# Storing the edge counts target by chunk instead of chunk by target in a fused graph and mixture-of-experts kernel

## The chip, the cores and the metric

The kernel runs on one core of one Trainium2 chip. The metric is the device time of one execution in microseconds (us): the median of 3 runs, 3417.4 us before the change (3412.79 to 3418.47). One further execution was profiled; it took 3412.11 us, and all rows of the trace come from it.

## The reference, cut to what matters

There are 3125 nodes of 256 features and 100,000 edges (source, target, weight). Each of two layers adds to every node a graph term, a linear-attention term, and then passes it through a routed layer of 8 experts. The change touches only what serves the two graph terms:

```python
# layer 0: weighted sum over the incoming edges
gathered = support[edge_src] * edge_weight[:, None]
act_neighbor = jax.ops.segment_sum(gathered, edge_dst, num_segments=N_NODES)
# layer 1: unweighted sum, scaled by the degrees of both ends
out_deg = jax.ops.segment_sum(ones, src, num_segments=n)
in_deg = jax.ops.segment_sum(ones, dst, num_segments=n)
msg = (h * rsqrt(clip(out_deg, 1.0))[:, None])[src]
agg = jax.ops.segment_sum(msg, dst, num_segments=n)
agg = agg * rsqrt(clip(in_deg, 1.0))[:, None]
```

## The kernel before, in words

**Tiling.** The nodes are cut into NB = 25 blocks of B = 125 targets, and the sources into 25 chunks of 125. The edges of a target block become a dense adjacency matrix: on the 125 partitions stand the sources of a chunk, and for each chunk c and target d there is one number. Two such matrices are kept for each block: the weights (`adj`, f32, used at once by layer 0) and the plain counts of edges (`count_cur`, bf16, 25 x 128 numbers on each partition), in two buffers each, for even and odd blocks. `count_cur[0]` lies in the tile `count_a` and `count_cur[1]` in `w_qc`; `adj` lies in `w_adj`.

**Layer 0, one block.** VectorE makes one-hot matrices from the edge slots in four groups k (`onehots`, lines 1505 to 1509). TensorE multiplies them (`adjacency`, line 755), four target pairs at a time, into one of two PSUM banks, 16 times a block (q). After each, ScalarE (`keep_adjacency`, line 1126) copies 200 f32 values of the bank into `adj` (line 1137) and the 200 counts into `count_cur` (line 1138), and only then frees the bank (`adj_ps_free`), which TensorE's next step but one waits for. `aggregate(b)` (line 781) interleaves the adjacency of block b + 1 with the product of block b's adjacency with the features `xg`, then adds one tail tile (`tails`, line 1530, with a transfer by POOL), and closes with a "zero" product that signals `agg_full`. `keep_counts` (line 1146) then stores the counts to DRAM (781 KB), and `keep_aggregate` (line 1150) copies the sums out of PSUM, signals `agg_free`, without which TensorE doesn't open the next block, and stores them. Both stores are issued by ScalarE and share its queue.

**VectorE's order in layer 0.** It is written out by hand. For every block: `graph_ahead` makes the one-hots of groups 2 and 3 of block b + 1 and then `out_degrees(b)` (line 1518), one `tensor_reduce` over the whole count buffer; then `tails(b)`; then `onehots` for groups 0 and 1 of block b + 2. Blocks 0 to 8 run one after the other with nothing else. Blocks 9 to 24 run four to a step (`layer0`, lines 953, 1249 and 1806), each between stages of the node-wise work (turn and project, normalise, hidden layer, gates); in the first of the four, VectorE's signal `v_full` for the next stage stands behind `hots(0)`, that is, behind `out_degrees`, `tails` and the next one-hots. In the second ScalarE's square root (`root`), and in the fourth its exponential, stands between the two halves of `keep_adjacency`. At the end of each step `step_ready` (line 1177) makes ScalarE wait until the last store of sums has landed.

**Layer 1.** Nothing is built again. POOL loads the counts of block b + 2 (`counts_in`, line 578), casts those of block b + 1 from bf16 to f32 into `adj` (`adjacency_in`, line 582, the cast on line 587), and then, in the same `gather(1, b)`, issues the two transfers of block b's tail (lines 605 and 608), for which TensorE waits at the end of the block. Blocks 0 to 5 run one after the other, the others between stages of the attention and the feed-forward layer.

Of the kernel before, what the change touches and what calls it, by code (L numbers as in the profile page):

```python
# [21 lines left out]
BF16 = mybir.dt.bfloat16  # L22
I32 = mybir.dt.int32
ALU = mybir.AluOpType
ACT = mybir.ActivationFunctionType
AX = mybir.AxisListType

N, E, D = 3125, 100000, 256
B = 125
NB = N // B  # L30
# [4 lines left out]
QJ = 4  # L35
# [29 lines left out]
ds = bass.ds  # L65


def take(eng, sem, n=1):

    eng.wait_ge(sem, n)  # L70
    eng.sem_clear(sem)  # L71
# [19 lines left out]
def program(nc, a, out):  # L91
    ctx = ExitStack()
    with ctx:
        def sb(name, shape, dt=F32):
            return ctx.enter_context(nc.sbuf_tensor(name, shape, dt))

        def sem(name):
            return ctx.enter_context(nc.semaphore(name))
# [58 lines left out]
        count_a = sb("count_a", [128, NB * 64])  # L157
# [27 lines left out]
        adj = [w_adj[0:B, NB * 128 * i:NB * 128 * (i + 1)].rearrange("p (c d) -> p c d", c=NB) for i in range(2)]  # L185
# [6 lines left out]
        w2m = w_x[:, :].rearrange("p (j n) -> p j n", j=JF)  # L192
        w_qc = sb("w_qc", [128, NB * 64])
        wqkv1 = w_qc[:, 0:KC * 3 * D].rearrange("p (c n) -> p c n", c=KC)
        count_cur = [t[0:B, :].bitcast(BF16).rearrange("p (c d) -> p c d", c=NB) for t in (count_a, w_qc)]
        wn = sb("wn", [128, KC, D])
        wo = sb("wo", [128, KC, D])
        kvo = sb("kvo", [128, KC, D])
# [15 lines left out]
        def cut(at, n, parts=B):  # L214
            return arena[0:parts, at:at + n]
# [25 lines left out]
        deg_all = cut(17800, NB * HW).rearrange("p (b n) -> p b n", b=NB)  # L241
# [47 lines left out]
        counts_copied = sem("counts_copied")  # L289
# [226 lines left out]
        def _(pool):  # L516
            chain = Chain(pool, pool_s)
# [43 lines left out]
            for g in range(NS):  # L561
                for i in range(G):
                    b = G * g + i
# [14 lines left out]
            def counts_in(b):  # L578

                pool.dma_start(flat(count_cur[b % 2]), counts[b * B:b * B + B, :]).then_inc(count_in[b % 2], 16)  # L580

            def adjacency_in(b):

                pool.wait_ge(count_in[b % 2], 16 * (b // 2 + 1))
                if b >= 2:
                    take(pool, adj_used[b % 2])
                pool.tensor_copy(adj[b % 2], count_cur[b % 2]).then_inc(counts_copied, 1)
                take(pool, counts_copied)
                pool.sem_inc(adj_in[b % 2], 1)
                if b + 2 < NB:  # L590
                    counts_in(b + 2)
# [500 lines left out]
        def _(act):  # L1092
            chain = Chain(act, act_s)
# [32 lines left out]
            def keep_adjacency(par, groups=ALL, new=False):  # L1126

                wide = lambda t, g: t.rearrange("p c (h j) -> p j h c", h=2)[:, QJ * g:QJ * g + QJ, :, :]
                if groups[0] == 0 and not new:
                    take(act, count_stored[par], 16)  # L1130
                    take(act, count_used[par])
                for k in groups:
                    for q in range(GJ // QJ):
                        g = k * (GJ // QJ) + q
                        take(act, adj_ps_full[q % 2])
                        ps = ps_adj[q % 2][0:B, 0:2 * HW * QJ].rearrange("p (j k h c) -> p j k h c", j=QJ, k=2, h=2)
                        act.activation(wide(adj[par], g), ps[:, :, 0, :, :], ACT.Copy)  # L1137
                        last = act.activation(wide(count_cur[par], g), ps[:, :, 1, :, :], ACT.Copy)  # L1138
                        if g < 15:
                            last.then_inc(adj_ps_free[q % 2], 1)  # L1140
                if groups[-1] == GR - 1:
                    chain(last)
                    act.sem_inc(adj_ps_free[1], 1)
                    act.sem_inc(count_full[par], 1)
# [71 lines left out]
            for s in range(NS):  # L1216
# [3 lines left out]
                for i in range(G):  # L1220
                    act.activation(row_b[:, i, 0:D], row_b[:, i, 0:D], ACT.Square, accum_out=st[:, 0, i:i + 1])
                    last = act.activation(row_b[:, i, D:2 * D], row_b[:, i, D:2 * D], ACT.Square,
                                          accum_out=st[:, 1, i:i + 1])
                chain(last)
                for i in range(G):
                    last = act.activation(row_b[:, i, 2 * D:3 * D], row_b[:, i, 0:D], ACT.Square,
                                          accum_out=st[:, 2, i:i + 1])
# [129 lines left out]
        def _(dve):  # L1357
            chain = Chain(dve, dve_s)
# [65 lines left out]
            with dve.Fori(0, NS) as s:  # L1424
                for i in range(G):
                    last = dve.bn_stats(bn6[:, i, :], flat(x_big[:, ds(s * G + i, 1), :]))
                chain(last)
                for i in range(G):
                    last = dve.bn_aggr(mv[:, i, :], bn6[:, i, :])
# [4 lines left out]
                for i in range(G):  # L1434
                    rows_i = flat(x_big[:, ds(s * G + i, 1), :])
                    last = ts(rows_i, rows_i, mv[:, i, 0:1], rs[:, i:i + 1], ALU.subtract, ALU.mult)
# [81 lines left out]
            def out_degrees(b, par):  # L1518

                take(dve, count_full[par])  # L1520
                chain(dve.tensor_reduce(deg_all[:, ds(b, 1), NB:].rearrange("p b n -> p (b n)"), count_cur[par], AX.X, ALU.add))
                dve.sem_inc(count_used[par], 1)
                chain.restart()

# [179 lines left out]
            for c in range(KC):  # L1704
                last = ts(kvf[:, D * c:D * c + D], ps_kv[:, D * c:D * c + D], st2[:, c:c + 1], 1.0 / math.sqrt(N),
                          ALU.mult, ALU.mult)
# [225 lines left out]
            for h in range(4):  # L1932
                p = slice(DH * h, DH * h + DH)
                kv = ps_kv[p, 0:258].rearrange("p (c n) -> p c n", c=KC)
                dve.tensor_copy(kvd[p, :, DH * h:DH * h + DH], kv[:, :, DH * h:DH * h + DH])
                last = dve.tensor_copy(kvd[p, :, 128 + h:129 + h], kv[:, :, 128:129])
# [144 lines left out]
```

## Time and profile before

| what | value |
|---|---|
| median of 3 runs | 3417.4 us |
| the profiled execution, its own time | 3412.11 us |
| its span, first to last instruction | 3410.5 us |
| mean granted TensorE clock | 0.838 |
| TensorE products busy | 2484.1 us (73%) |
| VectorE busy | 1166.1 us (34%) |
| ScalarE busy | 1083.1 us (32%) |
| POOL busy | 587.4 us (17%) |

Shares are of the whole span, which holds stages with different limits; the graph part of layer 0 runs from about 459 to 1584 us and the one of layer 1 from about 2180 to 2968 us. A group of rows is read as: line, engine, operation, output <- input, shapes, count | busy us, mean ns of one | idle of the engine just before them and what ended it.

### The profile page before, as it was taken

Reading aid. Unit: us, or ns where it says so; the run is one execution under the profiler, and the core shown is the slowest. Engines: PE = TensorE matmul, PEld = TensorE weight load, DVE = VectorE, ACT = ScalarE, POOL = GpSimd, SP = SyncE. Lnnn points to the kernel's source line nnn. Section 1 sums busy time; section 2 is a strip of 40 time slices with the busy share of each in tenths; the row PEclk is TensorE's granted clock in tenths of the full one; section 3 lists DMA queues with packets and bytes.
Section 4 is the critical chain, followed back from the end, with each engine's and each line's share of the span. In section 5 each row is a group of like instructions: output and inputs, shape, how many; then the busy total and the mean of one; then the engine's idle time right before and its main releaser. Section 6 shows DMA issues by size and latency. Waiting matters only on the chain.

```text
span 3410.5 us, 39172 instructions
## 1 busy us (share of the span) xinstructions
PE 2484.1 (73%) x11905; PEld 1986.4 (58%) x11906; DVE 1166.1 (34%) x2489; ACT 1083.1 (32%) x1985; POOL 587.4 (17%) x482
## 2 busy tenths in 40 slices
PE   0455579987967869787489926588787877853887
PEld 0223368876756757666378814366565655642776
DVE  3233357765253544532100043202333233221111
ACT  2312157775544445542133321001111111111222
POOL 1222001010010010102112100131212121212544
PEclk9777669999879789897689968798788878776999
DMA  3222011111011010112322132321212112023443
GB/s 109 72 91 80 34 41 41 40 47 39 27 43 37 24 56 28 42 37 82 94 77 74 53 116 100 88 65 33 70 42 73 51 52 62 25 73 87 82 93 63
DMA packets 168994, 208.46 MB, mean 61 GB/s; under 512 B 59830, under 2 KB 137399, under 8 KB 168860
## 3 DMA queue, kind: packets, MB, share of 16 engines
q0 software_dynamic: 75168, 89.11, 11.3%
q1 hardware_dynamic: 80342, 88.80, 8.1%
q10 hardware_dynamic: 13350, 28.87, 2.4%
q8 instruction: 71, 1.16, 0.1%
q14 instruction: 63, 0.52, 0.0%
HBM read 114.91 MB, written 93.74 MB: 61 GB/s over the span
## 4 chain that ended last, share of the span: by engine, by line
PE 57%; DMA 15%; another core or an unknown queue 14%; DVE 4%; SPq 3%; ACT 3%; issue 3%; ACTq 0%; DVEq 0%; POOL 0%; POOLq 0%
PE bank L708 53%; DMA agg_rows<-agg_t 8%; PE bank L714 4%; DMA arena<-agg_rows 3%; DMA counts<-count_a 1%; SPq L478 1%; ACT t L1099 1%; SPq L395 1%; SPq L471 1%; DMA rows_b<-arena 0%; SPq L476 0%; DMA out_rows<-arena,ids_cur 0%; DVE arena L1824 0%; DMA w_qc<-counts 0%
## 5 line engine op out<-in xcount | busy, mean ns | idle before, releaser
L708 PE MATMUL bank<-xg,w_adj 125*125 125x256 f32 (+1 forms) x2500 | 664.6, 405 | 10.7 <-POOLq L71 10.7
L708 PE MATMUL bank<-arena,row_hot 128*125 128x100 f32 x3200 | 448.8, 289 | 115.3 <-remote 70.9
L708 PEld LDWEIGHTS bank<-arena,row_hot 128*125 128x125 f32 x3200 | 443.5, 206 | 152.0 <-issue 130.5
L708 PEld LDWEIGHTS bank<-xg,w_adj 125*125 125x125 f32 x2500 | 463.8, 198 | 77.0 <-issue 11.9
L714 PE MATMUL bank<-ident,arena 125*128 125x125 f32 x700 | 158.4, 351 | 409.2 <-remote 307.0
L714 PEld LDWEIGHTS bank<-ident,arena 125*128 125x128 f32 x700 | 95.8, 174 | 469.3 <-issue 464.6
L708 PE MATMUL bank<-t,w_h 128*128 128x250 f32 (+1 forms) x1184 | 329.6, 432 | 16.2 <-remote 10.6
L1137 ACT ACTIVATE w_adj<-bank 125x200 f32<-125x200 f32 x400 | 213.3, 533 | 334.7 <-PE bank L708 324.8
L1505 DVE TENSOR_TENSOR row_hot<-iota_all,arena 128x2000 f32<-128x2000 f32 x100 | 223.9, 2239 | 270.2 <-PE bank L708 263.9
L708 PEld LDWEIGHTS bank<-t,w_h 128*128 128x128 f32 x1184 | 232.4, 202 | 110.4 <-issue 58.7
L708 PE MATMUL bank<-w_adj,arena 128*125 128x256 f32 x1024 | 241.8, 394 | 0.0
L1138 ACT ACTIVATE count_a<-bank 125x200 bf16<-125x200 f32 x208 | 227.6, 1094 | 5.6 <-issue 5.6
L708 PEld LDWEIGHTS bank<-w_adj,arena 128*125 128x125 f32 x1024 | 197.6, 197 | 30.5
L1138 ACT ACTIVATE w_qc<-bank 125x200 bf16<-125x200 f32 x192 | 210.0, 1094 | 0.0
L1099 ACT ACTIVATE t<-bank 128x250 f32<-128x250 f32 (+1 forms) x225 | 90.9, 404 | 245.0 <-PE bank L714 237.9
L637 POOL DMA_INDIRECT out_rows<-arena,ids_cur x60 | 119.8, 1996 | 150.1 <-DVEq L1791 126.7
L655 POOL DMA_INDIRECT sorted_in<-arena,pos_cur x75 | 89.4, 1191 | 229.0 <-DVEq L1747 188.7
L1118 ACT ACTIVATE arena<-bank,b_col 128x375 f32<-128x375 f32 (+1 forms) x160 | 83.0, 522 | 118.0 <-PE bank L708 118.0
L608 POOL DMA_INDIRECT xg<-feat,edge_tail x50 | 72.4, 1448 | 276.5 <-DMA edge_tail<-in_edges 234.5
L1158 ACT ACTIVATE agg_t<-bank 125x256 f32<-125x256 f32 (+1 forms) x50 | 19.1, 383 | 315.5 <-DMA agg_rows<-agg_t 282.3
L575 POOL DMA_DIRECT2D arena<-slots x25 | 14.6, 586 | 580.7 <-DVEq L1515 412.0
L1789 DVE TENSOR_TENSOR arena<-bank,be 125x256 f32<-125x256 f32 x94 | 39.9, 425 | 213.1 <-PE bank L708 212.9
(312 smaller groups left out, 2989.7 us busy)
## 6 DMA issues: line engine op xcount, KB each, us to landing
sorted_in<-pad_rows POOLq DMA_DIRECT2D x16, 878.4 KB, 16.8
arena<-sorted_in SPq DMA_DIRECT2D x49, 251.0 KB
counts<-count_a ACTq DMA_DIRECT2D x13, 781.2 KB
count_a<-counts POOLq DMA_DIRECT2D x13, 781.2 KB, 7.7
counts<-w_qc ACTq DMA_DIRECT2D x12, 781.2 KB
w_qc<-counts POOLq DMA_DIRECT2D x12, 781.2 KB, 6.1
arena<-rows_b SPq DMA_DIRECT2D x5, 1875.0 KB
w_adj<-in_L_ffn_Wd POOLq DMA_DIRECT2D x8, 1024.0 KB
```

The costliest lines, as they stand in the source:

```text
L395: sp.dma_start(x_big[:, 5 * i:5 * i + 5, :], xv[:, 5 * i:5 * i + 5, :]).then_inc(l_x, 16)
L608: pool.indirect_dma_start(xg[:, NB, 0:D], None, feat, bass.IndirectOffsetOnAxis(ap=idx_tail[:, 0:1], axis=0)).then_inc(tail_full, 16)
L637: pool.indirect_dma_start(out, rows_of, y_out[:, i, :], None, bounds_check=N - 1, oob_is_err=False, compute_op=ALU.add).then_inc(y_landed[ ...
L655: pool.indirect_dma_start(sorted_in, bass.IndirectOffsetOnAxis(ap=pos_cur[:, k, i:i + 1], axis=0), src[:, i, :], None).then_inc(scattered, 16)
L708: return pe.matmul(o, w, r, start=first, stop=last, skip_group_check=not check)
L714: return pe.transpose(ps[:, at:at + n], src, ident[0:n, 0:n])
L1099: chain(act.activation(t4[:, 0:n, B * i:B * i + B], ps_t[i % 2][:, 0:n * B].rearrange("p (k n) -> p k n", k=n), ACT.Copy))
L1118: last = act.activation(ht[:, slot + j, lo:hi], ps_h[half][:, 0:hi - lo], func, bias=b(j))
L1137: act.activation(wide(adj[par], g), ps[:, :, 0, :, :], ACT.Copy)
L1138: last = act.activation(wide(count_cur[par], g), ps[:, :, 1, :, :], ACT.Copy)
L1505: tt(row_hot[:, k % 2, :, :], iota_all[:, :].unsqueeze(1).to_broadcast([128, GJ, B]), src[1].to_broadcast([128, GJ, B]), ALU.is_equal)
L1789: chain(tt(y_out[:, i, :], ps_y[i][0:B, 0:D], be[:, e % 2, :], ALU.add))
```

## The change

`count_cur` is seen as target by chunk, so that the 25 chunks of one target are neighbours (50 bytes), and targets lie 50 bytes apart. ScalarE's write on line 1138 now covers runs of 25 neighbouring bf16 values; before, each value lay 256 bytes from the last one. VectorE's reduce (line 1521), which sums over the targets, and POOL's cast (line 587), which fills the unchanged chunk-by-target `adj`, now step 50 bytes from one value to the next, where they read neighbours before. The stores and loads through DRAM stay flat copies of 6400 bytes for each partition. Nothing else changes: the same instructions in the same order, the same semaphores, the same bytes.

```diff
-        count_cur = [t[0:B, :].bitcast(BF16).rearrange("p (c d) -> p c d", c=NB) for t in (count_a, w_qc)]
+        count_cur = [t[0:B, :].bitcast(BF16).rearrange("p (d c) -> p d c", c=NB) for t in (count_a, w_qc)]
...
-                pool.tensor_copy(adj[b % 2], count_cur[b % 2]).then_inc(counts_copied, 1)
+                pool.tensor_copy(adj[b % 2], count_cur[b % 2].rearrange("p d c -> p c d")).then_inc(counts_copied, 1)
...
-                        last = act.activation(wide(count_cur[par], g), ps[:, :, 1, :, :], ACT.Copy)
+                        kept = count_cur[par].rearrange("p (h j) c -> p j h c", h=2)[:, QJ * g:QJ * g + QJ, :, :]
+                        last = act.activation(kept, ps[:, :, 1, :, :], ACT.Copy)
...
-                chain(dve.tensor_reduce(deg_all[:, ds(b, 1), NB:].rearrange("p b n -> p (b n)"), count_cur[par], AX.X, ALU.add))
+                chain(dve.tensor_reduce(deg_all[:, ds(b, 1), NB:].rearrange("p b n -> p (b n)"), count_cur[par].rearrange("p d c -> p c d"), AX.X, ALU.add))
```

## Rows read from the trace of the kernel before

**Rows 1.** Groups of instructions by line, ScalarE, whole span.
```profile
L1138 ACT ACTIVATE count_a<-bank 125x200 bf16<-125x200 f32 x208 | 227.6, 1094 | 5.6 <-issue 5.6
L1137 ACT ACTIVATE w_adj<-bank 125x200 f32<-125x200 f32 x400 | 213.3, 533 | 334.7 <-PE bank L708 324.8 <-remote 9.0
...
L1171 ACT ACTIVATE arena<-bank 128x192 f32<-128x192 f32 x25 | 8.3, 332 | 79.4 <-PE bank L708 74.5 <-DMA slots<-arena 5.0
```
**Rows 2.** TensorE's waits from 485 to 1590 us: us in total, times, longest.
```profile
PE bank L708 <- remote: 76.2, 13, 10.1
PE bank L708 <- ACT count_a L1138: 41.8, 11, 12.6
...
PE bank L708 <- ACT w_qc L1138: 2.5, 7, 0.4
```
**Rows 3.** Timeline of blocks of layer 0: openings and ends; a wait for the bank.
```profile
605.02 0.29 PE L708 MATMUL bank<-zero_r,zero_w 1*128 1x285 bf16 x1
...
605.14 0.27 ACTq L1148 DMA_DIRECT2D counts<-count_a  x1
...
605.71 0.19 ACT L1157 ACTIVATE arena<-bank 125x25 f32 x1 [0.91 <-DMA agg_rows<-agg_t]
...
606.37 0.29 PE L708 MATMUL bank<-zero_r,zero_w 1*128 1x285 bf16 x1 [1.06 <-ACTq L1159]
...
606.62 1.11 PE L708 MATMUL bank<-arena,row_hot 128*125 128x100 f32 x8
...
636.46 0.29 PE L708 MATMUL bank<-zero_r,zero_w 1*128 1x285 bf16 x1 [1.05 <-ACTq L1159]
...
665.46 0.29 PE L708 MATMUL bank<-zero_r,zero_w 1*128 1x285 bf16 x1 [1.06 <-ACTq L1159]
...
697.53 1.11 PE L708 MATMUL bank<-arena,row_hot 128*125 128x100 f32 x8 [0.36 <-ACT count_a L1138]
```
**Rows 4.** Timeline of VectorE over the end of the same block.
```profile
595.08 3.49 DVE L1521 TENSOR_REDUCE arena<-w_qc 125x3200 bf16 x1 [0.58 <-remote]
...
605.14 0.99 DVE L1509 TENSOR_TENSOR arena<-arena 128x800 f32<-128x800 f32 x1
```
**Rows 5.** Groups by line and shape, VectorE, whole span.
```profile
L1572 DVE TENSOR_REDUCE first_f<-w_adj 125x25 f32<-125x3125 f32 x1 | 3.4, 3408 | 0.0
...
L1911 DVE TENSOR_REDUCE inv_out<-arena 125x25 f32<-125x1250 f32 x1 | 2.5, 2464 | 0.2 <-DVE pos_cur L1746 0.2
...
L1599 DVE CAST arena<-arena 125x320 bf16<-125x320 f32 x5 | 2.4, 487 | 0.2
```
**Rows 6.** Busy us of PE, PEld, DVE, ACT and POOL (x instructions) in stretches, then granted clock, DMA share, GB/s.
```profile
605.00:635.00 30.00, 28.94 (x189) 25.94 (x188) 21.81 (x27) 22.58 (x34) 2.41 (x3) 0.94 0.12 39
665.00:694.00 29.00, 27.58 (x188) 24.60 (x188) 21.97 (x27) 22.57 (x35) 2.41 (x4) 1.00 0.12 40
```
**Rows 7.** Timeline in the first step of four blocks: VectorE and TensorE.
```profile
795.05 0.99 DVE L1509 TENSOR_TENSOR arena<-arena 128x800 f32<-128x800 f32 x1
795.49 2.88 PE L714 MATMUL bank<-ident,arena 125*128 125x125 f32 x13 [4.33 <-remote]
...
835.22 1.16 PE L708 MATMUL bank<-arena,row_hot 128*125 128x100 f32 x4 [9.14 <-remote]
```
**Rows 8.** The chain that ended last, behind the last block of layer 0.
```profile
1583.87 19.52 another core or an unknown queue
```
**Rows 9.** Timeline of POOL and TensorE in layer 1.
```profile
2179.88 13.76 PE L708 MATMUL bank<-xg,w_adj 125*125 125x257 f32 x50 [10.66 <-POOLq L71]
...
2208.59 1.22 PE L708 MATMUL bank<-xg,oh_tail 125*125 125x257 f32 x2 [14.84 <-DMA xg<-feat,edge_tail]
...
2225.05 2.85 POOL L587 CAST w_adj<-w_qc 125x3200 f32<-125x3200 bf16 x1 [5.41 <-PE bank L708]
...
2239.86 1.22 PE L708 MATMUL bank<-xg,oh_tail 125*125 125x257 f32 x2 [1.93 <-DMA xg<-feat,edge_tail]
...
2271.71 0.70 PE L708 MATMUL bank<-xg,oh_tail 125*125 125x257 f32 x2 [2.78 <-DMA xg<-feat,edge_tail]
```

## The prediction

> **What bounds the kernel now.** I read the groups by line for the price of the changed instructions, then TensorE's waits in layer 0, then timelines of single blocks to see who ends each wait, and last the same for layer 1.
>
> The 400 writes of counts (208 into one buffer, 192 into the other) take 1.094 us each, 437.6 us in all; the f32 write of the same 200 values takes 0.533 us, and a write of 192 neighbouring f32 values 0.332 us [rows 1]. So there is much to save on ScalarE. But TensorE is the engine that works through the block. Its waits that end with a count write sum to 44.3 us over 18 times [rows 2]. Of these, 14 are of 0.36 us, one near the start of a block, when TensorE wants the first bank back (the last line of [rows 3]): 5.0 us. The other four, one at the start of each step of four blocks, hold 39.3 us, the longest 12.6; there ScalarE itself had waited for the stores in its queue. A larger sum, 76.2 us in 13 waits [rows 2], ends with a "remote" signal, by the code VectorE's.
>
> At the end of a plain block TensorE's closing product starts at 605.02; ScalarE issues the store of the counts at 605.14 and copies the sums out from 605.71, TensorE opens the next block at 606.37 and wants the new one-hots at 606.62 [rows 3]. VectorE comes to that point only just in time: from the reduce of 3.49 us at 595.08 it goes without a pause through the tail to the one-hots of group 0, which end at 605.14 + 0.99 = 606.13 [rows 4]. With 0.1 us for the signal the slack is 0.4 us. Whatever makes the reduce longer by more than that is paid by TensorE.
>
> **What the change does, part by part.**
>
> *ScalarE's write* gets cheaper. The bounds are 1.09 us (a bf16 write stays as slow) and 0.34 us (the 192-value row, scaled to 200). I take 0.5 us, near the f32 write with its gaps [rows 1], since the runs of 25 are still broken by jumps and the write stands right behind that of line 1137: 0.6 us saved each, 240 us of busy time. On the path only this counts:
> - The 14 waits of 0.36 us. Six of them are in plain blocks, where I price the whole block below; eight remain: 2.9 us.
> - The four long waits end one pair of copies after ScalarE is let go: 4 x 0.6 = 2.4 us. ScalarE is let go when the store of sums has landed behind the store of counts, which is issued 0.6 us earlier: again 2.4 us.
> - ScalarE's root stands behind eight pairs; VectorE's norm and the next one-hots follow it, and TensorE gets them at 835.22 after 9.14 us [rows 7]. Four such places, and three with the exponential: 7 x 0.6 = 4.2 us.
> - The copy of the sums, at 605.71, starts 0.4 us behind the end of the closing product (605.02 + 0.29), and the issue of the store, 0.27 us, lies between [rows 3]. With the store issued earlier, 0.2 us of it goes (bounds: nothing and 0.27). It counts where VectorE isn't last, at the end of each step's second block: 0.8 us.
>
> Sum: 12.7 us gained.
>
> *VectorE's reduce* reads with a step of 50 bytes. The trace has one reduce that steps too, by 100 bytes, line 1911: 1250 values in 2.464 us. A reduce of 3125 neighbours takes 3.408 us [rows 5], as do the present ones (1.04 ns a value and 0.15 us on top). At that rate line 1911 would take 1.46 us; the step costs 0.81 ns a value. For 3200 values that is 2.6 us, and the reduce goes from 3.49 to 6.1 us. Bounds: nothing, and this 2.6 us; line 1911 is the same operation on the same engine and so the nearest row, and I take it. The one row with two-byte values that step is a write, line 1138, with 3.8 ns a value on top; I don't take it for a bound of a read, but keep a small chance that a read pays so.
> - Blocks 0 to 7 end as above: 2.6 - 0.4 = 2.2 us each, 17.6 us, and the 0.2 us of ScalarE is lost in it. After block 8 ScalarE waits for its stores anyway.
> - In the first block of each step `v_full` stands behind the reduce: TensorE waits 4.33 us until 795.49, just when VectorE has issued its last one-hot at 795.05 [rows 7]. Nothing covers it: 4 x 2.6 = 10.4 us.
> - Behind the second, third and fourth block of a step TensorE has the hidden layer, the gates or ScalarE's wait for the stores before it wants the next one-hots; these cover 2.6 us: nothing. If they didn't, it would be 12 x 2.6 = 31 us more, which I hold for excluded.
> - The last reduce lies beside the 19.5 us in which the chain waits for the transfer of the sums [rows 8]: nothing.
> - The longer gap also costs clock. Of the eight plain blocks two ran at 0.94 instead of 1.00; from opening to opening they took 30.1 us (606.37 to 636.46) instead of 29.0 (636.46 to 665.46), behind gaps of the same 1.06 us [rows 3, 6]. With gaps of over 3 us I expect it in the other six too: 6 x 1.1 = 6.6 us.
>
> Sum: 34.6 us lost.
>
> *POOL's cast* takes 2.85 us for 3200 values and then reads with the same step [rows 9]. No row of POOL steps. Bounds: nothing, and what VectorE pays, 2.6 us; I take 2.6 us, the only row of a stepping read. It is on the path at the start of layer 1, where TensorE waits 10.66 us for POOL, and in the tails of blocks 0, 2 and 4, where it waits 14.84, 1.93 and 2.78 us for a transfer that POOL issues behind the cast [rows 9]. Four times 2.6: 10.4 us. Blocks 1, 3 and 5 show no wait for the tail. Later the node-wise stages lie between cast and use; in each main step one cast stands behind ten scatters and may come late, but TensorE waits there for VectorE's norm right behind, which covers it.
>
> On this price the Trainium skill has a rule that differs: "GPSIMD Engine Reference", section "Performance pitfalls for Q7 kernels", says that a read of SBUF with a byte step above 8 costs about half as much again for each element. An estimate by it is 1.4 us a cast, and the sum would be 4.8 us smaller. No run here shows it yet.
>
> *Stores and loads* move the same bytes in the same pieces; nothing.
>
> **The sum.** 34.6 + 10.4 - 12.7 = +32.3 us. Against the profiled execution's own 3412.1 us (span 3410.5 and 1.6 us around it) this gives 3444.4 us. The median of the runs is 5.3 us above that execution, so I put 3417.4 + 32.3 = 3449.7, say 3449 us.
>
> **The rivals.**
> 1. *Stepping costs a read nothing at 50 bytes and two-byte values.* Then only ScalarE's gains stay, all 14 waits and the eight plain block ends with them: 5.0 + 2.4 + 2.4 + 4.2 + 0.8 + 8 x 0.2 = 16.4 us, 3401 us. For it: no row shows this very read. Against it: line 1911. It decides the sign at the block end, where a reduce longer by less than 0.4 us is free. Chance 0.14.
> 2. *A read pays half.* 1.3 us a reduce and a cast: 8 x 0.9 + 4 x 1.3 + 3.3 of clock + 4 x 1.3 - 12.7 = +8.2 us, 3426 us. Chance 0.12.
> 3. *ScalarE's write gets no cheaper,* because a bf16 write is slow in itself and the change doesn't do what it says: +45.0 us, 3462 us. For it: both slow groups are the only bf16 writes of ScalarE. Against it: VectorE writes 320 neighbouring bf16 values in 0.487 us, 1.05 ns each [rows 5], no more than its f32 work. Chance 0.07.
> 4. *A stepping read of two-byte values costs what the write did,* 3200 x 3.8 ns = 12.2 us a reduce and a cast: 8 x 11.8 + 4 x 12.2 + 6.6 + 4 x 12.2 - 12.7 = +186 us, 3603 us. Chance 0.04.
>
> The forecast has 0.63; its own range is 3432 to 3466 us, from the cast at nothing and the clock as it is to the cast at twice the step's price.
>
> **How the numbers follow.** The range 3410 to 3475 us takes in the forecast, rival 2 and rival 3 and leaves out 0.18. A measurement of this kernel can tell about 0.2%, 6.8 us, from no change. Faster by more: rival 1 and a little of rival 2, 0.16. Within: the lower part of rival 2 and of the forecast, 0.08. Slower: the rest, 0.76.
>
> **What would show it.** Line 1138 at about 0.5 us; line 1521 at about 6.1 us; line 587 at about 5.4 us. The 14 waits for a count write gone. In plain blocks a period of some 32 us instead of 29, with TensorE's first product after the opening held by VectorE, and a lower clock behind it; the wait before 795.49 at 6.9 us. In layer 1 the tail waits of blocks 0, 2 and 4 longer by as much as the cast. The prediction is wrong if line 1521 stays below 3.9 us, if the plain period doesn't grow although the reduce does, or if the layer-0 part ends earlier than before.

## The result, and the profile after

The changed kernel takes 3450.5 us (median of 4 runs, 3448.65 to 3453.61) beside 3415.1 us for the kernel before on the same chip (3408.39 to 3418.47): ratio 1.0107, 95% interval 1.0089 to 1.0125, slower by some 36 us. The profiled execution took 3453.6 us, its span 3452.0.

First the prices, from the groups of instructions by line of the changed kernel (one line was added, so line 1138 is now 1139 and 1521 is 1522):

```profile
L1137 ACT ACTIVATE w_adj<-bank 125x200 f32<-125x200 f32 x400 | 207.7, 519 | 588.1 <-PE bank L708 579.7 <-remote 8.3
...
L1139 ACT ACTIVATE count_a<-bank 125x200 bf16<-125x200 f32 x208 | 78.5, 377 | 6.0 <-issue 6.0
L1522 DVE TENSOR_REDUCE arena<-count_a 125x3200 bf16 (+1 forms) x13 | 74.7, 5748 | 6.9 <-remote 6.9
...
L587 POOL CAST w_adj<-count_a 125x3200 f32<-125x3200 bf16 x13 | 74.6, 5740 | 56.2 <-PE bank L708 56.2
```

ScalarE's write fell from 1.094 to 0.377 us [rows 1], VectorE's reduce rose from 3.49 [rows 4] to 5.75 us, POOL's cast from 2.85 [rows 9] to 5.74 us. All three instructions changed as the edit suggests; what remains is what each was worth to the path.

To see where, I take from the timelines when TensorE opens each block (its "zero" product of 285 columns) and subtract the same of the kernel before. Only the stretch named "last step, experts, first cast" ends otherwise, with the closing product of layer 1's block 0, behind the first two casts and that block's tail. This is my own table, of the profiled execution of every kernel that ran; us against the kernel before in each stretch:

```
                     to the    block 0   blocks   4 steps   last step,  layer 1:  steps of
                     first     with its  1 to 8   of        experts,    blocks 1  layer 1   rest
kernel               opening   adjacency (plain)  layer 0   first cast  to 6
(before, us)          454.2      64.0     234.2     815.3     642.0      110.9     691.9    397.9
after                  -1.6     -10.7     +29.0      -9.3      +4.6       +7.5     +19.1     +2.9
write_alone            -3.3     -11.2      -7.8     -13.0      +1.3       -1.4      -1.7     +3.0
vector_steps           -4.8     -11.1     +29.5      -8.3      -0.2       -2.1      -1.3     -2.3
pool_steps             -2.1     -11.1      -7.9     -12.8      +2.9       +5.6     +19.1     +4.5
reads_alone            -5.9      -0.6     +31.0     +17.8      +4.6       +6.0     +17.8     -1.5
reduce_early           -5.0      -9.2      -6.2      +9.6      +5.1       +5.7     +17.9     +0.7
tail_first             -3.9     -10.9     +28.9      -9.3      -6.1       -1.5     +18.4     +5.0
both_moves             -4.7      -8.5      -7.9     +20.2      -7.5       -1.3     +19.3     +6.9
before_moves           -4.3      -5.5      -0.1     +10.7      -7.3       -9.3      -4.6     -0.6
moves_where_free       -3.7      -8.6      -7.9      -4.8      -8.6       -1.6     +12.0     +3.4
cast_writes_across     -7.1     -10.9     +28.9      -7.4      +6.8       +6.7     +15.7     +5.9
short_runs             -4.8     -11.6      -7.9     -13.3      +1.1       -2.0      -0.9     +2.6
short_runs_moved       -0.6     -11.2      -7.9     -13.0      -5.4      -11.9      -6.4     +8.8
```

The first and the last column hold the same work in nearly every kernel and are still up to 9 us away from the kernel before: that is how much a single execution tells there. The columns between them that no edit touches mostly repeat within 1 to 2 us, but not always: reduce_early and both_moves do the same work in the steps of layer 0 and stand 10.6 us apart there (+9.6 and +20.2), with granted clocks of 0.861 and 0.849. A profiled execution is also up to 9 us away from its kernel's median (short_runs_moved 3364.6 and 3355.8 us). For the changed kernel the table reads: 10.7 won in block 0, 29.0 lost in the plain blocks, 9.3 won in the steps of layer 0, about 31 lost from the first cast to the end of layer 1's steps.

**The plain blocks.** Timeline of TensorE at an opening of the changed kernel:

```profile
604.93 0.29 PE L708 MATMUL bank<-zero_r,zero_w 1*128 1x285 bf16 x1 [0.96 <-ACTq L1160]
606.90 3.39 PE L708 MATMUL bank<-arena,row_hot 128*125 128x100 f32 x16 [1.68 <-remote]
```

Before, the first product of a block came 0.25 us behind the opening (606.37 to 606.62, [rows 3]). Now it waits 1.68 us for a signal that the profile calls remote, and the same 16 products then take 3.39 us; at full clock they take 1.98. VectorE's timeline beside it:

```profile
593.32 5.75 DVE L1522 TENSOR_REDUCE arena<-w_qc 125x3200 bf16 x1 [0.58 <-remote]
...
605.63 0.99 DVE L1510 TENSOR_TENSOR arena<-arena 128x800 f32<-128x800 f32 x1
```

The last one-hot of group 0 is ready at 606.62, 1.7 us after the opening. The windows of these blocks show the clock that goes with it (busy us of PE, PEld, DVE, ACT and POOL, then granted clock, DMA share, GB/s):

```profile
571.00:605.00 34.00, 30.88 (x189) 27.68 (x189) 24.54 (x28) 11.64 (x35) 2.74 (x4) 0.90 0.11 36
605.00:637.00 32.00, 29.20 (x189) 26.12 (x189) 24.11 (x27) 11.56 (x34) 2.35 (x4) 0.95 0.11 36
637.00:670.00 33.00, 30.40 (x188) 27.26 (x188) 23.94 (x27) 11.54 (x34) 2.21 (x4) 0.90 0.11 34
```

**Block 0** has no adjacency to hide behind: TensorE makes four groups on its own. Timelines of TensorE of the kernel before and of the changed one:

```profile
458.78 7.42 PE L708 MATMUL bank<-arena,row_hot 128*125 128x100 f32 x32 [4.17 <-remote]
...
466.25 7.36 PE L708 MATMUL bank<-arena,row_hot 128*125 128x100 f32 x32
```
```profile
457.17 6.94 PE L708 MATMUL bank<-arena,row_hot 128*125 128x100 f32 x32 [4.17 <-remote]
...
464.14 4.13 PE L708 MATMUL bank<-arena,row_hot 128*125 128x100 f32 x32
```

Before, TensorE stayed at 1.2 GHz until 492; now it is granted 2.4 GHz from about 464.

**The step of layer 0.** The prediction expected the wait before 795.49, of 4.33 us, at 6.9:

```profile
806.81 0.29 PE L708 MATMUL bank<-zero_r,zero_w 1*128 1x285 bf16 x1
813.15 5.09 PE L714 MATMUL bank<-ident,arena 125*128 125x125 f32 x20 [6.05 <-remote]
```

It is 6.05 us, 1.7 more than before, and 0.6 us more went ahead of it, where the last products waited for the tail's one-hots (the closing product comes 2.27 us behind the "zero" product of 16 columns, and came 1.71 us behind it before): the 2.3 us of the reduce are all paid here.

**Layer 1.** TensorE waited before its first block and for three tails (timeline):

```profile
2191.59 14.19 PE L708 MATMUL bank<-xg,w_adj 125*125 125x257 f32 x50 [13.52 <-POOLq L71]
...
2220.55 1.22 PE L708 MATMUL bank<-xg,oh_tail 125*125 125x257 f32 x2 [14.66 <-DMA xg<-feat,edge_tail]
...
2254.91 1.22 PE L708 MATMUL bank<-xg,oh_tail 125*125 125x257 f32 x2 [4.72 <-DMA xg<-feat,edge_tail]
...
2290.13 1.22 PE L708 MATMUL bank<-xg,oh_tail 125*125 125x257 f32 x2 [5.69 <-DMA xg<-feat,edge_tail]
```

Against [rows 9] that is +2.86, -0.18, +2.79 and +2.91 us: three of the four named places pay the cast's whole 2.9 us. The surprise is behind them, in the steps. TensorE's waits there (line waited for: us in total, times, longest), first of the kernel before, then of the changed one:

```profile
PE bank L714 <- remote: 67.9, 9, 9.4
PE bank L708 <- DVE oh_tail L1554: 32.0, 5, 7.8
```
```profile
PE bank L714 <- remote: 79.5, 12, 9.4
PE bank L708 <- DVE oh_tail L1555: 43.5, 5, 10.6
```

Each grew by 11.5 us. The second is four waits of 7.7 to 7.8 us that became 10.6 (the fifth, of 1.0 us, stayed). It is charged to VectorE's one-hot of the tail, but the tail isn't late: POOL issued its transfer at 2400.62, and it lands 4.2 us later. VectorE is late, because a small operation ahead of the one-hot (line 1995, on 5 values; line 1994 before the change) meets a cast. The timeline of VectorE before, and those of POOL, VectorE and TensorE of the changed kernel:

```profile
2394.90 2.40 DVE L1994 TENSOR_SCALAR sd<-arena 125x5 f32<-125x5 f32 x1 [0.34 <-DMA arena<-agg_rows]
```
```profile
2400.62 1.25 POOL L608 DMA_INDIRECT xg<-feat,edge_tail  x1 [7.07 <-issue]
2413.82 5.74 POOL L587 CAST w_adj<-count_a 125x3200 f32<-125x3200 bf16 x1 [11.95 <-PE bank L708]
2414.33 5.26 DVE L1995 TENSOR_SCALAR sd<-arena 125x5 f32<-125x5 f32 x1 [0.34 <-DMA arena<-agg_rows]
...
2424.21 1.22 PE L708 MATMUL bank<-xg,oh_tail 125*125 125x257 f32 x2 [10.62 <-DVE oh_tail L1555]
```

The operation takes 0.17 us where no cast runs. Here it ends 0.03 us after the cast, at 2419.59 behind 2419.56, and so it did before (2397.30 behind 2397.27). It is 2.86 us longer, and TensorE's wait 2.83.

The first has the same cause, in two other places. Line 1745 is a VectorE operation on 40 values, the first of those that compute positions in the experts' lists (line 1744 before the change). Timelines of POOL and VectorE, before and after:

```profile
2445.69 2.85 POOL L587 CAST w_adj<-w_qc 125x3200 f32<-125x3200 bf16 x1 [34.02 <-PE bank L708]
2447.75 0.84 DVE L1744 TENSOR_TENSOR lt<-lt,lg 125x40 f32<-125x40 f32 x1
```
```profile
2468.32 5.77 POOL L587 CAST w_adj<-w_qc 125x3200 f32<-125x3200 bf16 x1 [34.57 <-PE bank L708]
...
2470.38 3.77 DVE L1745 TENSOR_TENSOR lt<-lt,lg 125x40 f32<-125x40 f32 x1
```

An operation that takes 0.20 us elsewhere ends, both times, 0.05 to 0.06 us after the cast: 2448.59 behind 2448.54, and 2474.15 behind 2474.09. It is held as long as the cast runs. That happens in each of four steps (3.71 to 3.77 us instead of 0.84), 4 x 2.9 = 11.7 us; TensorE shows three new waits of 1.4 to 1.7 us behind it and one that grew by 2.9, 7.4 us in all. The other 4.1 us are in three waits behind line 1977, the addition of a bias, which the longer cast of the next block now meets. It took 1.49 us each time before the change. Source view, duration min/median/max in ns:

```profile
L1977 DVE TENSOR_TENSOR arena<-arena,bias x5: 1492/2474/3428, 2340.9 to 2993.8; 125x1280 f32<-125x1280 f32 x5
```

For lines 1745 and 1977, which have two inputs in SBUF, this agrees with the Trainium skill, "SBUF — State Buffer", section "Who interferes with whom": VectorE and GpSimd share one pair of ports, which the one that comes first holds for its whole instruction, and a VectorE operation with two SBUF inputs needs it while a GpSimd operation reads SBUF. Line 1995 has one input and is held in the trace all the same.

### The profile page after: what moved, and what is told of

It reads as the page before. It is cut to its first block, busy times and chain, and to the rows that moved or that the text cites. A ratio compares the mean times of both kernels' runs of the same rounds, so it can differ in the third digit from the quotient of the medians.

```text
span 3452.0 us, 39172 instructions
## 1 busy us (share of the span) xinstructions
PE 2493.5 (72%) x11905; PEld 1990.6 (58%) x11906; DVE 1249.8 (36%) x2489; ACT 807.0 (23%) x1985; POOL 653.1 (19%) x482
## 4 chain that ended last, share of the span: by engine, by line
PE 56%; DMA 15%; another core or an unknown queue 15%; DVE 4%; SPq 3%; ACT 2%; issue 2%; ACTq 0%; DVEq 0%; POOL 0%; POOLq 0%
PE bank L708 52%; DMA agg_rows<-agg_t 9%; PE bank L714 4%; DMA arena<-agg_rows 3%; DMA counts<-count_a 1%; SPq L478 1%; ACT t L1099 1%; DVE sd L1995 1%; SPq L395 1%; SPq L471 1%; DMA rows_b<-arena 0%; DMA out_rows<-arena,ids_cur 0%; SPq L476 0%; DVE arena L1825 0%
## 5 line engine op out<-in xcount | busy, mean ns | idle before, releaser
L637 POOL DMA_INDIRECT out_rows<-arena,ids_cur x60 | 119.7, 1995 | 150.7 <-DVEq L1792 126.6
L587 POOL CAST w_adj<-w_qc 125x3200 f32<-125x3200 bf16 x12 | 69.1, 5761 | 292.1 <-PE bank L708 289.3
L708 PE MATMUL bank<-t,w_adj 128*128 128x250 f32 x480 | 108.9, 381 | 1.0 <-ACTq L1190 1.0
L1510 DVE TENSOR_TENSOR arena<-arena 128x800 f32<-128x800 f32 x100 | 99.3, 993 | 3.5
```

What stands on the lines that cost most here:

```text
L587: pool.tensor_copy(adj[b % 2], count_cur[b % 2].rearrange("p d c -> p c d")).then_inc(counts_copied, 1)
L637: pool.indirect_dma_start(out, rows_of, y_out[:, i, :], None, bounds_check=N - 1, oob_is_err=False, compute_op=ALU.add).then_inc(y_landed[ ...
L708: return pe.matmul(o, w, r, start=first, stop=last, skip_group_check=not check)
L1510: last = tt(col_hot[k % 2][:, :, 0:HW], col_hot[k % 2][:, :, HW:], src[2].to_broadcast([128, GJ, HW]), ALU.mult)
```

## The experiments

### Taking the parts asunder

```diff
-... count_cur[par].rearrange("p d c -> p c d"), AX.X ...
+... count_cur[par].rearrange("p d c -> p (d c)").rearrange("p (c d) -> p c d", c=NB), AX.X ...
```

This is the edit to the reduce of the changed kernel. write_alone has it there and, alike, in POOL's cast; vector_steps has it in the cast alone, pool_steps in the reduce alone. reads_alone is the kernel before with the inverse: both reads step through a buffer that is written as of old. write_alone, vector_steps and reads_alone so return other values; the last column of the table, with the second layer's experts, moves no more for them (+3.0, -2.3, -1.5) than for kernels with the right values.

> The changed layout, but VectorE's reduce and POOL's cast read the same buffers as neighbours (the degrees and the adjacency of layer 1 are of permuted counts; left out is only the stepping). My theory, that all of the loss comes from the two stepping reads: line 1522 back at 3.49 us, line 587 at 2.85 us, plain blocks at 28.5 to 29 us from opening to opening, and 3388 us in all (3378 to 3402), as the changed kernel's 3451 less 29 for the eight plain blocks, 9 for the steps of layer 0 and some 28 for layer 1. By the prediction's own terms it is 3401 us. Rival, that the plain blocks grow because TensorE runs at the lower clock more often in the changed kernel for another reason than VectorE: they stay at 31 us or more, and the time stays above 3415 us.

> As the changed kernel, but POOL's cast reads neighbours (layer 1's adjacency is of permuted counts). My theory: layer 0 exactly as in the changed kernel (plain blocks 32 to 33.6 us, last reduce starting near 1592), layer 1 as before the change; 3451 less 28 to 31 = 3421 us (3414 to 3428). By the prediction's terms (34.6 for VectorE, 10.4 for POOL) it would be 3451 less 10 = 3440 us.

> As the changed kernel, but VectorE's reduce reads neighbours (the out-degrees are sums of permuted counts). My theory: plain blocks at 28.5 to 29 us, layer 1 slower by some 30 us than before the change: 3451 less 38 = 3413 us (3404 to 3420). By the prediction's terms 3451 less 35 = 3416 us, with only 10 of it in layer 1. If the loss in layer 1 is not the cast's but a later arrival of layer 0's output, then layer 1 is as short as before and the time is near 3390 us.

> The kernel before, with ScalarE's write as slow as it was, but the reduce and the cast read with a step of 50 bytes (they sum and cast permuted counts). My theory, that a slow write and a slow read add up: 3415 plus 38 (VectorE) plus 30 (POOL) = 3483 us (3470 to 3495). Rival, that ScalarE's 1.09 us writes leave slack in which the longer reduce hides: 3455 us or less.

Measured, on one chip, with 3410.4 us for the kernel before: write_alone 3376.9 us (ratio 0.9906, 0.9888 to 0.9924), vector_steps 3417.6 (1.0024, 1.0013 to 1.0035), pool_steps 3405.2 (0.9981, 0.9969 to 0.9993), reads_alone 3488.6 (1.0243, 1.0218 to 1.0268).

With medians, the write alone is worth -33.5 us, VectorE's reads +40.7 us on top of it, POOL's +28.2 us. The sum, +35.4 us, is what the whole change cost. The intervals are 4 to 6 us to either side, so the parts add up within that, and the closer agreement is chance. Each was mis-sized: I had 12.7, 34.6 and 10.4. My theory's 3388 us for write_alone was too high by 11 us (below the range's lower end of 3378 by one), the others lie inside theirs. The terms of the prediction give each of the three too high (3401, 3440, 3416). The rival for the plain blocks falls: with reads of neighbours they run at full clock throughout. Windows of write_alone:

```profile
505.00:533.00 28.00, 27.03 (x188) 24.40 (x187) 21.54 (x27) 11.53 (x34) 3.24 (x3) 1.00 0.12 40
533.00:561.00 28.00, 27.05 (x187) 24.41 (x187) 21.63 (x27) 11.55 (x34) 3.13 (x3) 1.00 0.13 41
```

A plain block takes 28.3 us in it (29.3 before, 32.9 after). The 4.6 us between 28.3 and 32.9 are twice what the reduce grew by. Some 1.7 us is the later one-hots; the larger part, 2.8 us on average over the eight blocks, is clock, and the rows show how much: in the block from 571.28 the products behind the gap took 3.68, 1.10, 1.84 and 1.37 us where a block at full clock has 1.98, 0.62, 1.01 and 1.05, so 3.3 us; in the block from 604.93 (0.95 in its window) 1.7 us.

reads_alone refutes its rival: a slow write hides none of the reads. In the steps of layer 0 it is even worse than the sum (+17.8 where -9.3 + 13.0 = +3.7 stands for the reads with the new write). Of these 17.8 us 14 are clock (granted 0.850 in this stretch, 0.864 before), so one execution can't tell whether the parts add up there.

### Is it the place of the reduce, and of the cast?

```diff
 def graph_ahead(half, par, b):
-    onehots(half, par, HI)
     out_degrees(b, 1 - par)
+    onehots(half, par, HI)
```
```diff
 def gather(layer, b, feat, before):
     ...
-    if layer == 1 and b + 1 < NB:
-        adjacency_in(b + 1)
     ...
     with pool.Fori(0, n) as c:
         ...
+    if layer == 1 and b + 1 < NB:
+        adjacency_in(b + 1)
```

reduce_early is the changed kernel with the first edit, tail_first with the second (the cast comes behind the loop that loads the tail), both_moves with both; before_moves is the kernel before with both.

> The changed kernel, with the reduce of a block moved ahead of the one-hots of the groups 2 and 3 of the next one, into the 4.7 us in which VectorE waits for TensorE to hand back group 0. The output stays the reference's. If what a block pays is the place of the reduce just before the tail and the one-hots of group 0, the plain blocks fall from 32 to 33.6 us to 29 us or less, and with the four places in the steps it saves 30 to 42 us: 3415 us (3405 to 3422). Rival, that VectorE has no room for 5.76 us anywhere in a block and only moves the wait to group 2: plain blocks stay above 31 us, and the time above 3437 us.

> The changed kernel, with the tail's loads issued by POOL ahead of the cast for the next block instead of behind it, in layer 1. The output stays the reference's. If layer 1 pays for the cast because the tail's transfer is queued behind it, the cast goes off the path but for the first one: layer 1 gets shorter by at least 27 us, and more where the wait of 7.8 us for the tail was there before the change as well: 3405 us (3385 to 3424). Rival, that TensorE waits for the cast itself (the adjacency of the next block), which now comes 4 us later: no gain, 3445 us or more.

> The changed kernel with both moves. They lie in different layers, so the gains add: the sum of reduce_early and tail_first, near 3370 us (3350 to 3390). If it is above 3390 us, one of the two moves does not hold beside the other.

> The kernel before the change, with both moves and the old layout. If the reads were the whole reason of the loss and are now hidden, the cheaper write of ScalarE shows at last: this kernel is slower than both_moves by some 10 to 30 us. If ScalarE's write was never worth anything to TensorE, the two are equal within 5 us, or this one is the faster.

Measured, with 3411.1 us for the kernel before: reduce_early 3437.2 us (1.0074, 1.0050 to 1.0097), tail_first 3432.8 (1.0060, 1.0042 to 1.0078), both_moves 3423.8 (1.0029, 1.0012 to 1.0046), before_moves 3399.4 (0.9956, 0.9939 to 0.9973). All four totals missed: each kernel won where I had looked and lost where I had not. That before_moves is faster than both_moves, by 24 us, is no sign of a worthless write: write_alone has shown its worth, and both_moves still pays for the stepping reads in the steps of layer 1 (+19.3 against -4.6). In those of layer 0 it stands at +20.2 against +10.7, but 9.7 us of that are clock, and reduce_early has +9.6 with the same work.

*reduce_early* settles the plain blocks: -6.2 us against before, instead of +29.0. The reduce still takes 5.76 us, but now lies beside products of TensorE. Its timeline at an opening, TensorE and VectorE:

```profile
532.42 0.29 PE L708 MATMUL bank<-zero_r,zero_w 1*128 1x285 bf16 x1 [0.97 <-ACTq L1160]
...
532.68 1.98 PE L708 MATMUL bank<-arena,row_hot 128*125 128x100 f32 x16
...
533.75 5.75 DVE L1522 TENSOR_REDUCE arena<-count_a 125x3200 bf16 x1
...
539.83 2.24 DVE L1506 TENSOR_TENSOR row_hot<-iota_all,arena 128x2000 f32<-128x2000 f32 x1 [0.34 <-remote]
```

No wait at the opening, and full clock. In the steps of layer 0 the same move costs 19 us (+9.6 instead of -9.3): where TensorE waits for the second half of the one-hots right behind VectorE's norm, the reduce now stands between. That wait, 9.35 us in the changed kernel, is here:

```profile
929.17 2.00 PE L708 MATMUL bank<-arena,row_hot 128*125 128x100 f32 x8 [15.38 <-remote]
```

It is 6.0 us longer, about the length of the reduce, and so are all seven such waits (8.43 or 9.35 us become 14.3 to 15.4); in return the four waits ahead of `v_full` fall from some 6.1 to 1.83 us.

*tail_first* starts the cast at another time, and so tests what it holds (TensorE's waits in the steps of layer 1):

```profile
PE bank L714 <- remote: 92.9, 9, 13.3
...
PE bank L708 <- DVE oh_tail L1555: 23.8, 5, 5.5
```

The wait charged to oh_tail falls from 43.5 to 23.8 us, below the 32.0 us of the kernel before: line 1995 meets no cast now and takes 0.17 us. But 13.4 us come back in the wait for VectorE's norm, and the steps as a whole gain 0.7 us. Outside the steps it gains 20 us (-6.1 and -1.5 instead of +4.6 and +7.5), where the tail's transfer really was queued behind the cast. Line 1745 is free as well. Source view, duration min/median/max in ns, changed kernel and tail_first:

```profile
L1745 DVE TENSOR_TENSOR lt<-lt,lg x5: 199/3766/3768, 2470.4 to 3132.5; 125x40 f32<-125x40 f32 x5
```
```profile
L1745 DVE TENSOR_TENSOR lt<-lt,lg x5: 199/199/201, 2444.8 to 3109.2; 125x40 f32<-125x40 f32 x5
...
L1977 DVE TENSOR_TENSOR arena<-arena,bias x5: 1491/5192/6699, 2318.8 to 2969.8; 125x1280 f32<-125x1280 f32 x5
...
L2007 DVE TENSOR_SCALAR arena<-arena x5: 958/3814/4847, 2408.3 to 3079.1; 125x1280 f32<-125x1280 f32 x5
```

The last two lines are why the steps gain nothing: the cast now holds the bias addition of line 1977 (1.49 us alone) and line 2007 (0.96 us alone), four times each, for 27 us in all. TensorE's wait for the norm is 25.0 us above that of the kernel before (92.9 against 67.9).

*before_moves* also shows block 0 without the cheap write but with the clock up early (timeline of TensorE):

```profile
461.96 1.12 PE L708 MATMUL bank<-arena,row_hot 128*125 128x100 f32 x8
463.60 2.35 PE L708 MATMUL bank<-arena,row_hot 128*125 128x100 f32 x16 [0.52 <-ACT count_a L1138]
466.40 1.11 PE L708 MATMUL bank<-arena,row_hot 128*125 128x100 f32 x8 [0.45 <-ACT count_a L1138]
```

TensorE now waits 0.45 to 0.5 us for ScalarE again and again. Block 0 is 5.5 us shorter than before by the clock, and the cheap write takes another 3 to 6 us (both_moves, with the same moves, stands at -8.5, the kernels without them at -10.7 to -11.6). Why the clock rose early is open: in the one profiled execution of each kernel it rose by 465 in all eleven with the cheap write and in one of three with the slow one (in reads_alone it rose at 479), and the work ahead of it is the same in all. So it isn't shown that the cheap write brings the early clock.

### The moves where they are free, and another way to a cheap write

```diff
+late = b < NQ or (b - NQ) % AP == 3
```
```diff
-pool.tensor_copy(adj[b % 2], count_cur[b % 2].rearrange("p d c -> p c d")) ...
+pool.tensor_copy(adj[b % 2].rearrange("p c d -> p d c"), count_cur[b % 2]) ...
```
```diff
-last = act.activation(wide(count_cur[par], g), ps[:, :, 1, :, :], ACT.Copy)
+across = lambda v: v.rearrange("p j h c -> p c h j")
+last = act.activation(across(wide(count_cur[par], g)), across(ps[:, :, 1, :, :]), ACT.Copy)
```

moves_where_free is the changed kernel with the reduce ahead of the one-hots in blocks 0 to 8 alone, and the cast behind the tail's loads only where the first line holds (NQ is 6 and AP is 4: blocks 0 to 5, and one of four after them). cast_writes_across is the changed kernel with the second edit, short_runs the kernel before with the third.

> The changed kernel, with the reduce moved forward in blocks 0 to 8 alone (not in the node-wise steps, where both_moves and reduce_early lost 10 us that the changed kernel gains), and the tail's loads ahead of the cast only in layer 1's blocks 0 to 5 and in one block of four of each step. The output stays the reference's. If the two moves lost in the steps what they had won, because reduce and cast came late there: 3451 - 37 for layer 0 and - 20 for layer 1 = 3394 us (3384 to 3406). If a move in the plain blocks is given back later whatever the steps do, it stays near both_moves, 3415 us or more.

> The changed kernel, but POOL's cast reads the counts as neighbours and steps on its f32 output instead (512 bytes), with the same result. If POOL pays for two-byte reads that step: line 587 back near 2.9 us and the time as in vector_steps, 3417 us (3410 to 3425). If it pays for any operand that steps: line 587 at 5.7 us or more and 3450 us or more.

> The kernel before with its chunk-by-target buffer and its reads of neighbours, but ScalarE walks each group with the four targets innermost, so that it writes runs of 4 neighbouring bf16 values (8 bytes) and reads PSUM across. The output stays the reference's. If the 1.09 us were the price of writing two-byte values one by one, short runs already help: line 1138 at 0.4 to 0.6 us, and with nothing to pay on VectorE and POOL the time is that of write_alone, 3377 us (3370 to 3390). Rival, that only long runs are cheap, or that reading PSUM across costs as much: line 1138 stays above 0.9 us and the time within 8 us of the kernel before.

Measured, with 3409.3 us for the kernel before: moves_where_free 3390.1 us (0.9939, 0.9915 to 0.9962), cast_writes_across 3443.5 (1.0097, 1.0074 to 1.0119), short_runs 3373.9 (0.9892, 0.9868 to 0.9917).

moves_where_free came out as expected in its total, and so the changed layout can be made faster than the kernel before. In layer 1's steps it still loses 12.0 us: the cast no longer holds the operation ahead of the tail's one-hot (0.17 us), but still the one on 40 values (3.71 to 3.77 us, four times), and now the one of 0.96 us too (3.23 to 4.76 us, four times).

cast_writes_across gains nothing that the intervals show; line 587 came as its second case said, and the total 7 us below it. Source view of the cast:

```profile
L587 POOL CAST w_adj<-count_a x13: 5561/5590/5757, 2183.2 to 2977.9; 125x3200 f32<-125x3200 bf16 x13
L587 POOL CAST w_adj<-w_qc x12: 5582/5705/5722, 2194.2 to 2950.6; 125x3200 f32<-125x3200 bf16 x12
```

POOL pays the same whether it steps by 50 bytes on the bf16 input or by 512 on the f32 output.

short_runs is the answer to what ScalarE paid for. It keeps the old buffer and all its reads, and only walks the 200 values in another order, four targets innermost. Source views of the write, the reduce and the cast:

```profile
L1139 ACT ACTIVATE count_a<-bank x208: 338/370/385, 456.5 to 1515.7; 125x200 bf16<-125x200 f32 x104
L1139 ACT ACTIVATE w_qc<-bank x192: 360/369/382, 475.5 to 1462.9; 125x200 bf16<-125x200 f32 x192
L1522 DVE TENSOR_REDUCE arena<-w_qc x12: 3485/3486/3487, 519.1 to 1506.9; 125x3200 bf16 x10, 125x25 f32<-125x3200 bf16 x2
L587 POOL CAST w_adj<-count_a x13: 2851/2852/2881, 2137.2 to 2905.8; 125x3200 f32<-125x3200 bf16 x13
```

Runs of four bf16 values (8 bytes) cost 0.370 us, as little as runs of 25 (0.377); only single values cost 1.094. Reading PSUM across costs nothing visible. The time is that of write_alone within 3 us, with nothing paid elsewhere. The Trainium skill, "SBUF — State Buffer", section "Specifications (TRN2)", says that SBUF's lines have 16 bytes and need at least two accesses each for full rate; by that rule four neighbours are enough and single values are not, as measured. That the f32 write, which steps by 512 bytes for every value, takes only 0.519 us shows that the rule alone doesn't set the price.

The last kernel, short_runs_moved, is short_runs with the two moves in the places of moves_where_free; its edits are those shown above.

> The kernel short_runs with the two moves in the places of moves_where_free. With reads of neighbours the reduce is covered where it stands, so the first move should be worth nothing in the plain blocks (0 to 3 us); in layer 1 the wait for the tail behind a cast of 2.85 us was there before the change already, and putting the tail first takes 10 to 20 us of it: 3374 - 13 = 3361 us (3353 to 3368). If the moves only pay back the price of stepping reads, it stays at 3374 us.

Measured, inside the expected range: 3355.8 us (median of 5, 3352.54 to 3364.6) beside 3419.0 us of the kernel before (median of 9), ratio 0.9817, 0.9790 to 0.9844. By ratio that is 0.75% below short_runs, some 25 us where 13 were expected; the intervals (0.9790 to 0.9844 and 0.9868 to 0.9917) don't touch. The table places the gain between the experts and the steps of layer 1 (-5.4, -11.9 and -6.4 against +1.1, -2.0 and -0.9), and none in layer 0, as expected. In the steps the four waits charged to oh_tail are 5.4 to 5.5 us instead of 7.7, as line 1995's counterpart meets no cast. It is the fastest of all.

## Why the prediction was right in sign and size, and where its steps failed

The forecast, 3449 us, met the 3450.5 us because two errors cancelled, which is luck.

- **ScalarE's price**: 0.5 us was put near the f32 write; it is 0.377, close to the lower bound. All 14 waits of 0.36 us went, as said.
- **ScalarE's gain**: 12.7 us forecast, 33.5 measured. Three parts. In the steps of layer 0 it gives 13.0 us, which is what the terms add up to; singly the runs show only the root and the exponential (seven waits 0.7 us shorter, 9.14 to 8.43 and 10.06 to 9.35), and 2.5 us of the 13.0 are clock. In the plain blocks it gives 7.8 us (29.3 to 28.3 us each): six blocks gain 0.7 us, 0.6 of it at the wait that the profile marks with 0.36 and 0.1 at the opening, and the two that ran at the lower clock gain 1.8 us. The forecast had dropped it there, because VectorE would be late anyway; but with a stepping read TensorE's earlier end only becomes a longer wait, so the true reduce term is larger by the same amount. And block 0's own adjacency gives 11 us; it has no term in the sum. I had read TensorE's waits from 485 on, while the adjacency of block 0 begins at 458. Most of these 11 us come with the clock, of which the cause is open.
- **VectorE's price**: 6.1 us forecast from line 1911, 5.76 measured: 0.71 ns a value for the step instead of 0.81.
- **VectorE's cost**: 34.6 us forecast, 40.7 measured. That the plain blocks pay for what the reduce grew beyond its slack is shown by vector_steps and reduce_early: the first products come 1.7 us later in each of eight blocks, 14 us where 17.6 were forecast. The mis-sized term is the clock: 1.1 us in each of six blocks was taken from the milder gaps of before; with gaps of 3 us between products it is 1.7 or 3.4 us in each of eight, 22 us in all, where write_alone loses nothing. The period, 32.9 us for the "some 32", comes out near all the same. `v_full` pays at its place (4.33 to 6.05 us, and 0.6 ahead of it), 9 us for the 10.4, but over the four steps the reads cost 4.7 us: the four long waits for a count write at the steps' starts, 38.8 us in write_alone, are 33.5 us in vector_steps. The blocks called covered were covered: the waits of 8.44 and 9.35 us are the same with and without the stepping reduce.
- **POOL's price**: 5.4 us forecast, 5.74 measured, twice 2.85. The Trainium skill's half as much again for a read with a byte step above 8 ("GPSIMD Engine Reference", "Performance pitfalls for Q7 kernels") would have been 4.3 us, an estimate; here the measurement decides.
- **POOL's cost**: 10.4 us forecast, 28.2 measured. The named places are nearly right: three of four pay 2.8 to 2.9 us, block 0's tail nothing. The step that failed is "TensorE waits there for VectorE's norm right behind, which covers it". The cast doesn't run beside VectorE's work but holds it: the operation ahead of the tail's one-hot, the one on 40 values, and a bias addition are longer by what the cast grew, or by a part of it, and TensorE's waits in the steps by 11.5 us twice. Before the change four waits of 7.7 to 7.8 us already stood in the profile under VectorE's name, with 2.3 us of a held operation in each; I had looked only for waits on the transfer itself.
- **Rivals**: the free read (3401 us) falls on the durations; had it held, the time would have been 3377. Half the price, no cheaper write and the price of the write all fall on the durations.

So the forecast was short by 20.8 us on the side of the gain and by 6.1 + 17.8 us on the side of the loss. The layer-0 part alone was forecast at +21.9 us and came at +7.4 at the last opening before the experts; layer 1 was forecast at +10.4 and came at about +31.

## What to carry to other kernels

When a strided write is dear, first change the order in which the one instruction walks its values: runs of four bf16 neighbours were enough, and no reader had to pay. Price a longer instruction at every place where its engine issues it, and follow each wait through to the engine that really ends it; a wait with VectorE's name can be a POOL cast that holds a VectorE instruction. Such an instruction shows in the source view, as one whose longest duration is many times its shortest, and in tail_first moving the cast only changed which one it held. A gap before TensorE's products is paid twice, in time and in clock, so a long reduce belongs beside the products and not just ahead of the operand they wait for, and only in those stages where that is so.

## What the runs showed of the hardware beyond that

- A bf16 write of ScalarE costs 1.094 us for 200 single values and 0.370 to 0.377 us in runs of 4 or 25, the f32 write of the same shape 0.519 us with single values.
- Reading 3200 bf16 values with a step of 50 bytes costs VectorE's reduce 0.71 ns and POOL's cast 0.90 ns a value on top; for POOL a stepping f32 output costs as much.
- A two-input VectorE operation of 0.20 us took 3.71 to 3.77 us when it met a running POOL cast, and ended 0.06 us after it; one of 0.17 us with one input took 5.26 to 5.34 us and ended 0.03 us after it; one of 1.49 us ended 1.36 us after it.
- After a gap of 3 us TensorE's first products ran at 1.2 GHz for 3.4 or 6.8 us, 1.7 or 3.4 us lost a block.
